# TensorE's dense steps dealt out anew among the chunks of a gated delta-rule kernel

### What is the reference?

```python
x = x + layernorm(attn(layernorm(x)))
x = x + layernorm(ffn(layernorm(x)))

def attn(x):                       # 16 heads of 64
    q, k, v, gate = x @ Wq.T, x @ Wk.T, x @ Wv.T, x @ Wg.T
    beta  = sigmoid(x @ Wb.T)
    alpha = exp(-exp(A_log) * softplus(x @ Wa.T + dt_bias))
    q, k  = q / norm(q) / 8, k / norm(k)
    def step(S, t):                # the scan over 2048 tokens
        S = S * alpha_t
        S = S + k_t (outer) ((v_t - k_t @ S) * beta_t)
        return S, q_t @ S
    return (rmsnorm(ys) * silu(gate)) @ Wo.T + bo

def ffn(x):                        # blocks of 32 rounded to a grid of 6 bits
    return quantize(x) @ quantize(weight).T + bias
```

### What was edited?

In two tables, `WO` and `FF`, every slot that takes dense steps has three entries (output half, first step, end), one per part. Slots 5, 9 and 13 keep one step each, in part 1. The others go to slots 6, 8, 10 and 12, 14, 0. Slot 8 now holds the end of the first half and the beginning of the second, and so does slot 14. The waits for a PSUM half to be free move with the half's first step, from part 0 to part 1 in slots 5, 8 and 14. The number of steps is as before.

```diff
--- before.py
+++ after.py
@@ -1006,7 +1006,12 @@
                              start=False, stop=True).then_inc(*tick(name, (p, oh)))
 
 
-        EARLY, LATE = ((0, 1), (1, 2), (2, 4)), ((4, 5), (5, 6), (6, 9))
+
+        WO = {5: ((0, 0, 0), (0, 0, 1), (0, 1, 1)), 6: ((0, 1, 3), (0, 3, 5), (0, 5, 7)),
+              8: ((0, 7, 9), (1, 0, 1), (1, 1, 3)), 9: ((1, 3, 3), (1, 3, 4), (1, 4, 4)),
+              10: ((1, 4, 6), (1, 6, 8), (1, 8, 9))}
+        FF = {12: ((0, 0, 1), (0, 1, 3), (0, 3, 5)), 13: ((0, 5, 5), (0, 5, 6), (0, 6, 6)),
+              14: ((0, 6, 9), (1, 0, 2), (1, 2, 3)), 0: ((1, 3, 5), (1, 5, 7), (1, 7, 9))}
 
         def post(q, slot, part):
 
@@ -1025,40 +1030,29 @@
                     if part == 0:
                         e.wait_ge(*at("ctx", p))
                     turn_post(s_cx, *((0, 2), (2, 4), (4, 8))[part], ("ctf", p))
-                if slot in (5, 8) and part == 0:
-                    if slot == 5:
-                        e.wait_ge(*at("cte", p))
-                    if p >= 2:
-                        e.wait_ge(*at("ffr", (p - 2, 0 if slot == 5 else 1)))
-                if slot == 5:
-                    dense(p, s_wo, "wof", 0, 0, *EARLY[part])
-                if slot == 6:
-                    dense(p, s_wo, "wof", 0, 0, *LATE[part])
-                if slot == 8:
-                    dense(p, s_wo, "wof", 0, 1, *((0, 1), (1, 2), (2, 3))[part])
-                if slot == 9:
-                    dense(p, s_wo, "wof", 0, 1, *((3, 4), (4, 5), (5, 6))[part])
-                if slot == 10 and part == 0:
-                    dense(p, s_wo, "wof", 0, 1, 6, 9)
+                if slot == 5 and part == 0:
+                    e.wait_ge(*at("cte", p))
+                if (slot, part) in ((5, 1), (8, 1)) and p >= 2:
+                    e.wait_ge(*at("ffr", (p - 2, 0 if slot == 5 else 1)))
+                if slot in WO:
+                    oh, n0, n1 = WO[slot][part]
+                    dense(p, s_wo, "wof", 0, oh, n0, n1)
             if 2 <= q <= NPAIR + 1:
                 p = q - 2
                 if slot == 11:
                     if part == 0:
                         e.wait_ge(*at("xd", p))
                     turn_post(s_cx, *((0, 2), (2, 4), (4, 8))[part], ("xdf", p))
-                if slot in (12, 14) and part == 0:
-                    if slot == 12:
-                        e.wait_ge(*at("xde", p))
-                    if p + 1 < NPAIR:
-                        e.wait_ge(*at("wor", (p + 1, 0 if slot == 12 else 1)))
-                if slot == 12:
-                    dense(p, s_wf, "ff", 32, 0, *EARLY[part])
-                if slot == 13:
-                    dense(p, s_wf, "ff", 32, 0, *LATE[part])
-                if slot == 14:
-                    dense(p, s_wf, "ff", 32, 1, *EARLY[part])
+                if slot == 12 and part == 0:
+                    e.wait_ge(*at("xde", p))
+                if (slot, part) in ((12, 0), (14, 1)) and p + 1 < NPAIR:
+                    e.wait_ge(*at("wor", (p + 1, 0 if slot == 12 else 1)))
+                if slot in (12, 13, 14):
+                    oh, n0, n1 = FF[slot][part]
+                    dense(p, s_wf, "ff", 32, oh, n0, n1)
             if q >= 3 and slot == 0:
-                dense(q - 3, s_wf, "ff", 32, 1, *LATE[part])
+                oh, n0, n1 = FF[0][part]
+                dense(q - 3, s_wf, "ff", 32, oh, n0, n1)
 
         e.wait_ge(*at("wo", "all"))
         values(0)
```

### What does the profiler show before the change?

How to read it: one execution, slowest core, us unless ns; L and a number is a source line. 1 busy time by engine, 2 the same in 40 slices (tenths; PEclk the granted TensorE clock), 3 DMA queues, 4 the chain that set the end, 5 groups by cost and what they waited for, 6 DMA issues and landing times.

```text
span 1618.4 us, 32688 instructions; the slowest of 8 cores (1598.6 to 1618.4 us)
## 1 busy us (share of the span) xinstructions
PE 1163.2 (72%) x9982; PEld 619.7 (38%) x10096; DVE 996.2 (62%) x2435; ACT 770.2 (48%) x2059; POOL 987.4 (61%) x882
## 2 busy tenths in 40 slices
PE   0568888888888427777777877777777767777752
PEld 0234444444444214444433433433443434334320
DVE  1335767776545114566777776777777777767752
ACT  0146565556566313345455455455454454554432
POOL 6123364355232394765797697797797797897522
PEclk9789999999999755658778688887868888879766
DMA  9935444434343689836666666666865775864000
GB/s 157 179 88 183 133 170 149 133 134 171 108 161 119 165 185 195 182 83 131 143 146 143 131 150 151 150 145 137 170 137 126 170 145 118 184 140 102 28 26 26
DMA packets 184690, 222.32 MB, mean 137 GB/s; under 512 B 86819, under 2 KB 107587, under 8 KB 184522
## 3 DMA queue, kind: packets, MB, share of 16 engines
q1 hardware_dynamic: 176570, 207.61, 52.5%
q0 software_dynamic: 7952, 12.62, 5.1%
HBM read 168.49 MB, written 63.96 MB: 144 GB/s over the span
## 4 chain that ended last, share of the span: by engine, by line
PE 41%; DVE 20%; issue 15%; POOL 9%; ACT 8%; DMA 4%; SPq 2%; another core or an unknown queue 1%; DVEq 0%; POOLq 0%; ACTq 0%
PE bank L739 11%; PE bank L921 6%; PE bank L1002 4%; PE bank L911 3%; DMA w_v<-Wv 3%; PE bank L944 2%; PE bank L900 2%; DVE p_ L1542 2%; POOL ya L687 2%; POOL ya L689 2%; DVE p_ L1552 2%; PE bank L884 2%; PE bank L974 2%; DVE p_ L1546 2%; DVE bank L1548 2%
## 5 line engine op out<-in xcount | busy, mean ns | idle before, releaser
L1542 DVE TENSOR_TENSOR p_<-tx_,bank 128x128 f32<-128x128 f32 x256 | 72.4, 283 | 253.2 <-PE bank L921 183.2
L921 PE MATMUL bank<-bd,utc 64*64 64x64 f32 (+3 forms) x1280 | 158.6, 330 | 83.1 <-ACT utc L1213 61.7
L1237 ACT ACTIVATE bd<-ad,hm 128x96 f32<-128x96 f32 (+1 forms) x512 | 187.0, 419 | 38.1 <-DMA sqk<-qm_ 38.1
L569 POOL TENSOR_TENSOR kd_<-kh_,gneg_ 128x1024 f32<-128x1024 bf16 x16 | 30.4, 1902 | 248.1 <-PE bank L765 194.9
L911 PE MATMUL bank<-idf,u_ 128*64 128x128 f32 x224 | 75.6, 338 | 138.5 <-ACT u_ L1223 75.1
L665 POOL TENSOR_TENSOR pd<-are,tx_ 128x512 f32<-128x512 f32 (+2 forms) x96 | 160.7, 1674 | 0.0
L921 PEld LDWEIGHTS bank<-bd,utc 128*64 128x64 f32 (+1 forms) x1280 | 86.2, 169 | 177.8 <-issue 174.2
L1213 ACT COPY utc<-bank 64x128 f32<-64x128 f32 x224 | 57.9, 259 | 200.9 <-PE bank L911 200.9
L1223 ACT COPY u_<-bank 128x32 f32<-128x32 f32 x224 | 40.6, 181 | 213.9 <-DVE p_ L1552 213.7
L944 PE MATMUL bank<-wo_,idb 128*128 128x512 bf16 x297 | 126.1, 489 | 2.0 <-issue 2.0
L911 PEld LDWEIGHTS bank<-idf,u_ 128*64 128x64 f32 x224 | 26.9, 120 | 210.3 <-issue 208.2
(11 more groups left out here) (196 smaller groups left out, 3094.9 us busy)
## 6 DMA issues: line engine op xcount, KB each, us to landing
are<-sdc SPq DMA_DIRECT2D x64, 1024.0 KB, 13.9
x_<-x SPq DMA_DIRECT2D x16, 512.0 KB, 6.5
sk<-k_ SPq DMA_DIRECT2D x16, 512.0 KB, 6.3
skt<-kt_ SPq DMA_DIRECT2D x16, 512.0 KB, 2.9
sqt<-qt_ SPq DMA_DIRECT2D x16, 512.0 KB, 3.6
sa<-am_ SPq DMA_DIRECT2D x16, 512.0 KB, 4.1
sqk<-qm_ SPq DMA_DIRECT2D x16, 512.0 KB, 5.3
lkt<-skt SPq DMA_DIRECT2D x32, 256.0 KB, 16.0
```

What stands on the lines that cost most here:

```text
L921: mm = e.matmul(r[h2 * 64:(h2 + 1) * 64, :, lo * 8:hi * 8], s_utc[0:k1, u0 + h2 * 64:u0 + (h2 + 1) * 64], bd[:, h2, :, (lo - 1) * 8:(hi - ...
L1237: block = e.activation(out=bd[:, :, hp], in_=ad, func=AF.Copy, scale=s_hm[:, hp:hp + 1])
L1542: first = e.tensor_tensor(p1, sq4(t3, 0), row4(r3[:, :, 0:4]), ALU.mult)
```

### How long did it take before?

| | before |
|---|---|
| median of 3 runs | 1617.29 us (1611.43 to 1675.97) |
| the profiled execution's own time | 1619.96 us |
| its span on the slowest core | 1618.4 us |
| spans of the 8 cores | 1598.6 to 1618.4 us |
| granted TensorE clock, mean of a core | 0.824 to 0.833 |
| busy share PE, VectorE, ScalarE, GpSimd | 72%, 62%, 48%, 61% |
| chain that ended last: PE, VectorE, issue, GpSimd, ScalarE | 41%, 20%, 15%, 9%, 8% |

### What was predicted before the run?

The second stage was taken as bound by one chunk's chain across VectorE, TensorE and ScalarE. Terms -0.35 + 0.8 + 0.3 - 0.2 gave +0.55 us a pair, 16 times, about 9 us: 1626 us, 8 in 10 between 1599 and 1645.

### What happened to the run time?

The edit cost 2.0% of the run time.

| | before | after |
|---|---|---|
| median of 5 runs each | 1613.30 us | 1649.64 us |
| ratio, with its 95% interval | | 1.0203 (1.0167 to 1.0238) |
| spans of the 8 cores in the profiled execution | 1598.6 to 1618.4 us | 1629.1 to 1643.0 us |
| granted TensorE clock, mean of a core | 0.824 to 0.833 | 0.801 to 0.816 |

The change made the kernel 2.0% slower. A ratio leaves disturbed executions out, so it need not be the ratio of two medians. The forecast was 1626 us, between 1599 and 1645.

The account below looks back on a forecast made before the run.

Parts of the forecast that it names:

- Odd slots win, slot 5 some 0.6 us: Slot 5: with its dense steps gone, the next turn no longer waits behind two of them, winning about 0.6 us.
- Slot 6 gives 0.25 us back for one step more: Slot 6: it gets one dense step more and gives back some 0.25 us of the win.
- Slots 10 and 11 lose 0.8 us, since the output half ends behind the queries and ScalarE's copy comes late: Slot 10: output half 1 ends some 1.5 us later, behind the queries; ScalarE's copy begins late, the turn slides about 0.8 us.
- Slots 8 and 9 are held by GpSimd: nothing: Slots 8 and 9: GpSimd's rounding holds them and the dense steps don't touch it, so no change.
- Slots 12 and 13 cancel, slot 14 costs 0.2 us and slot 0 0.1: Slots 12 and 13: about nothing together; slot 14, with three steps ahead of the update, adds 0.2 us, slot 0 0.1.
- 0.2 us of slack off the sum: Whole pair of windows: 0.2 us taken off the summed cost for slack that could not be seen.
- The other side, 1588 us: Even slots absorb steps in TensorE's 0.6 us waits, three odd slots give 0.6 us each: 1588 us; over 2% faster, chance 0.10.

### Why was the prediction wrong?

The forecast was 1626 us, nearly no change; measured were 1649.64 us against 1613.30, 2.0% slower.

A pair of windows has 16 slots, one for each chunk, and takes some 60 us. Times of slots are means of 96 cases, a case being one slot of one pair on one core.

**The main cause** is TensorE's granted clock. With dense steps gone from the odd slots TensorE idles more in them (in one pair it was busy 1.92 of the 3.53 us of slot 5, 3.10 of 3.54 before), it runs 27.8 us of each pair of windows at the low level (1.2 GHz) where it ran 22.2 us before, and the even slots that now hold five or six steps pay for it: slot 14 takes 2.94 us at the high level (2.4 GHz) and 4.91 us at the low one, slot 6 took 3.19 us at a mean clock of 0.82 before and 4.73 us at 0.51 after. What shows it: in the changed kernel with matmuls that nobody reads in some of TensorE's waits, five more of them per pair in slots 9 and 13, with no step moved and no wait taken away, brought the ratio to the kernel before from 1.0203 to 0.9999, and slot 14 from 4.58 us at a clock of 0.57 to 2.99 us at 0.98. It is the place of the low clock that counts, not its sum: without those five matmuls the same kernel already ran only 13.9 us of each pair at the low level and was no faster than the change alone, since slot 14 with its six steps was low in 72 of 96 cases. And a small part is not the clock: the kernel before, with 18 unread matmuls per pair in its waits, stood at 0.9951, so some 0.5%, barely clear of the noise, stay between the two arrangements, the five matmuls' own time included.

The Trainium skill (TensorE: Matmul & The Clock Gate, section "Part 1: The HAM clock gate (the "warmup" mystery)") says that "the default state is throttled, and activity releases the throttle". The traces agree: work added in slot 5 alone raised the clock of slot 6 from 0.51 to 0.86. The same section's table lists two states of the gate, at 1.2 and 2.4 GHz; in the records of all the kernels measured here, on all cores, every level is 0.5 or 1.0.

Point by point:

- *Odd slots win, slot 5 some 0.6 us.* This step failed. Slot 5 took 3.53 us before and 3.54 after. Before, the last dense step and ScalarE's run of copies and normalisation ended almost together, and only TensorE's end was looked at; ScalarE's timeline before has its copy of half the solution at the end of that run, done at 1037.81, 0.25 us ahead of the turn at 1038.06:

```profile
1036.52 1.23 ACT L1290 ACTIVATE ff_<-ff_,sm 128x1024 f32<-128x1024 f32 x1
1037.65 0.16 ACT L1223 COPY u_<-bank 128x32 f32<-128x32 f32 x1
```

  After, the same run ends at 1040.68, again 0.25 us ahead of the turn at 1040.93, so ScalarE held the slot both times:

```profile
1038.26 1.22 ACT L1231 ACTIVATE bd<-ad,hm 128x224 f32<-128x224 f32 x3
1039.38 1.23 ACT L1284 ACTIVATE ff_<-ff_,sm 128x1024 f32<-128x1024 f32 x1
1040.52 0.16 ACT L1217 COPY u_<-bank 128x32 f32<-128x32 f32 x1
```

- *Slot 6 gives 0.25 us back for one step more.* The gravest step: it was 1.54 us. The price was that of a step, and the clock at which the other steps run was taken as given. The two levels were in the profile before: its slices show the clock mostly at 0.6 to 0.8 in the scan, and two dense steps took 0.95 us in slot 5 (1037.15, at a clock of 0.52) where three took 0.81 us in slot 6 (at 1.00):

```profile
1039.47 0.81 PE L1002 MATMUL bank<-wo_,ct 128*128 128x512 bf16 x3
```

- *Slots 10 and 11 lose 0.8 us, since the output half ends behind the queries and ScalarE's copy comes late.* The number came out, 0.57 us in slot 10 and 0.24 us in slot 11, but by luck. The copy did come late; its price was mis-sized. With those steps alone put back, ahead of the queries, slots 8 to 10 took 9.74 us in place of 9.84, so that the late copy cost 0.10 us a pair and not 0.8; slot 11 stayed at 4.75 us, and the kernel took 1648.46 us, ratio 1.0209. The rows that the forecast used showed a short slot 10 of 3.06 us. In 68 of 96 cases of the kernel before it took about 3.95 us, because VectorE's product L1599, which it makes ahead of the solve, had first to wait some 1.1 us for GpSimd; the first row is from the pair of the forecast, the second from the next pair:

```profile
1053.76 1.80 DVE L1599 TENSOR_TENSOR cx<-ya,sm 128x1024 bf16<-128x1024 f32 x1 [0.20 <-POOL ya L689]
1113.05 1.80 DVE L1599 TENSOR_TENSOR cx<-ya,sm 128x1024 bf16<-128x1024 f32 x1 [1.09 <-POOL ya L689]
```

  The late copy costs more where slot 9 is full. In the changed kernel with unread matmuls in the waits and in slots 9 and 13, putting the second output half back, less the two unread matmuls of slot 9, cut slots 8 to 10 from 10.18 to 9.75 us and the ratio from 0.9999 to 0.9943.
- *Slots 8 and 9 are held by GpSimd: nothing.* In effect right, if slots 8 to 10 are taken as one stretch, which ends with GpSimd's rounding and VectorE's product behind it. Slots 8 and 9 gave 0.23 and 0.25 us, and slot 10 took them up again: the three took 9.75 us before and 9.84 after. It shows in the kernel before alone: in the 28 cases with a short slot 10, slot 8 took 3.59 us at a mean clock of 0.56, in the other 68 it took 2.79 us at 1.00, and the three slots took 9.76 and 9.75 us. A low clock in slot 8 cost nothing there. In the changed kernel with work in slot 5 it did: slot 8 with its five steps was low in 37 cases, and in these the three slots took 13.70 us, with slots 9 and 10 at mean clocks of 0.54 and 0.79.
- *Slots 12 and 13 cancel, slot 14 costs 0.2 us and slot 0 0.1.* Slot 12 took 0.36 us more and slot 13 0.48 less, and slot 0 took 0.08 less. Slot 14 took 0.49 us more, of which 0.10 us at the high clock; the rest came from the cases at the low one.
- *0.2 us of slack off the sum.* There was no ground for it.
- *The other side, 1588 us.* It needed odd slots that give their steps' time back. At the high clock slots 9 and 13 do (0.23 and 0.41 us), but slot 10 takes back what slot 9 gives, and slot 5 gives nothing at either level.

Summed over slots 5, 6, 8 to 10 and 12 to 14, from cases at the high clock, the new arrangement takes 0.08 us a pair less than the old one, a rough figure, some of whose cases come from kernels with unread matmuls. As such the arrangement was nearly neutral; in whole kernels with the unread matmuls it stood some 0.5% behind, as said above. What the forecast lacked was the term for the clock. Repairing one slot did not do either: with work in slot 5, slot 6 fell to 3.08 us and the kernel still took 1652.07 us, because the low stretch lay over slots 8 to 10 instead. With the steps of slots 5 and 6 put back it took 1660.17 us. The attention's steps moved alone cost 1.2%, the quantized layer's alone 0.4%.

What stays open: why the low stretches fall on the slots on which they fall, and so which arrangement of steps would keep the clock high without unread work. No run tried that. Slots 0 to 4, of which only slot 0 got a step more, add 0.24 us of the 2.14 us that a pair takes longer; the clock is lower in slots 2 to 4 (in slot 2 0.67 after, 0.80 before), but no run isolates them. Nor does one isolate the 0.24 us of slot 11, where the clock fell from 0.75 to 0.68. When the steps of slots 9 and 10 were put back in a kernel with the high clock, slot 10 kept 3.95 us, not the mean of 3.56 in the kernel before with work in its waits; that mean holds 38 short cases of the kind told above, and in the other 58 it is 3.95 us as well.

### What carries over to other kernels?

Before dense filler work is moved in a kernel that is bound by a chain of latencies, read each stretch's granted clock beside its time: what the work is worth where it lies is also the clock that it keeps up for the next stretch. Price the receiving slots at the low level too (here six steps took 4.91 us instead of 2.94), and price the slots that give at what bounds them next, by all engines that end there. Where another engine holds several slots as one stretch, compare the stretch, not its slots, and look at several repetitions: one pair's rows can show the rarer case. If one slot is healed and the total stands still, look for the low stretch elsewhere before dropping the theory.

### What was not expected of the hardware?

More work made the kernel faster: eighteen unread matmuls of 512 columns per pair, in TensorE's waits, took the kernel before from 1614.67 to 1606.41 us (0.9951), and the changed kernel lost its 2% once slots 9 and 13 had five more. And a low stretch can move as a whole: in the changed kernel with work in slot 5, removing 1.65 us from slot 6 by raising its clock put 1.89 us into slots 7 to 10 by lowering theirs, so that the time at the low clock per pair hardly changed (27.8 to 28.5 us).
